# Second attention in one gather-and-scatter phase; edge scores moved into an input phase and beside the layer mixing

## Chip, cores and metric

One core of one Trainium2 chip. The metric is the device time of one execution in microseconds (us). Three runs of the kernel before gave a median of 2971.0 us (2966.25 to 2973.89).

## What is computed

3,125 nodes with 128 features, 50,000 edges sorted by `dst`, 128 attributes per edge. A first graph network of two layers (4 heads, weights by node and edge type) is followed by a mixture of the two layers' outputs and a layer norm. A second network then runs one attention of 8 heads over the same edges. Cut to what the change touches:

```python
edge_index = stack([src, dst]); h = relu(layernorm(x))
x = x + L0(h, src, dst, ...)            # two layers, outputs mixed by softmax(agg_w), layer norm
h = relu(layernorm(x))
# L1(h, edge_index, edge_attr): s, tgt = edge_index
xn = layernorm(h) * g1 + be1
q, k, v = xn @ Wq + bq, xn @ Wk + bk, xn @ Wv + bv
scores = einsum('ehd,ehd->eh', q[s], k[tgt]) / 4 + (edge_attr @ Wc + bc)     # 8 heads
p = softmax of scores over the edges of one tgt
out = zeros.at[s].add(p * v[tgt])
h2 = h + out @ Wo + bo
L1 = h2 + relu(layernorm(h2) @ W1 + b1) @ W2 + b2
```

## The kernel before, in words

Edges lie in 392 tiles of 128 (391 hold real edges), four tiles to a quad, 98 quads; nodes lie in 25 blocks of 128. A program is a row of phases. Each `Phase` has its own buffers and semaphores and ends in a barrier of all engines, so nothing of one phase overlaps the next. Inside a phase every engine runs a list of instructions in order and waits on semaphores. The kernel carries a path for any input (`any_...`) and one for inputs like this one (`window_...`); a word counted from the data (`unordered`) chooses, through `nc.If`. Here the window path runs. Its phases, in order:

- `load`, `order` (`load_inputs`, `count_inversions`): inputs and weights.
- `src_block_0`, `count_src_0`, `crowd`, `rels`, `norm_in` (`digits`, `count_keys`, `count_crowded`, `relation_weights`, `norm_phase`): the block number of each edge's source; how many edges of each of the 25 blocks come in each tile (28 steps: VectorE marks 14 tiles, TensorE sums with a matrix of ones, ScalarE keeps); one scan over all 9,800 counts (L520); the counts are written to DRAM (L441); `unordered`; weights times a factor; the first norm.
- `cols`, `windows`, `tab0`, `stream0`, `stream1`: the two layers, untouched but for the place of one buffer.
- `records` (L378, L385), `late` (L822 to L830): edge columns and late weights are loaded again.
- `src_block_w`, `counts_in` (L465 to L474), `place_w` (`place_keys`, L624 to L688): the rank of every edge among the edges of its source's block, as row number `g.pos` in the message buffer; and in the same loop the edge scores `edge_attr @ Wc + bc`: SyncE loads (L669), TensorE multiplies 448 columns at a time (L658), ScalarE adds the bias (L681) and issues the stores to `tile_rows` (L688).
- `mix` (`mix_layers`, `norm_phase`): mixing and three norms. VectorE does all but the square root of each norm, which ScalarE does (L897).
- `tab2w` (`plain_tables`): q, k, v of all nodes; q goes to the DRAM table `q_tab`.
- `attend` (`attention_scores`): GpSimd gathers the q rows of each tile's sources by one indirect DMA per tile (L2461) into a ring of 7 quads and waits for a slot to be free (`scored`); TensorE expands the k rows from one-hot sheets `oht` (L2509); VectorE multiplies (L2585) and reduces (L2590); a plan by slots (`make_attention_plan`, `side(u)`, four slots per quad) puts the softmax of a group of tiles and the division of `v` by the sums between them. SyncE loads the sheets and clears the message buffer in 51 stores (L2493).
- `spread_values` (`scatter_values`): TensorE expands `v` (L2741), VectorE weighs it (L2755), ScalarE writes the source's number beside it (L2765), GpSimd scatters one tile per indirect DMA to `messages` (L2776) out of a ring of 8 quads.
- `finish` (`finish_blocks`): per block of nodes the messages are loaded, summed by one-hot products, projected, and passed through the feed-forward net.

GpSimd's two loops are, cut:

```python
for q in reversed(range(QUADS)):                       # attend
    pool.wait_ge(scored, place(q + ASK_SLOTS) + 1)
    for t in tiles_of(q): nc.gpsimd.indirect_dma_start(out=ring..., in_=g.q_tab, ...)
for n in range(QUADS):                                 # spread_values
    pool.wait_ge(weighed, n + 1); pool.wait_ge(named, n + 1)
    for t in tiles_of(q): nc.gpsimd.indirect_dma_start(out=g.messages, ..., in_=ring...)
```

## Time and profile before

| | |
|---|---|
| median of 3 runs | 2971.0 us (2966.25 to 2973.89) |
| the profiled execution | 2968.56 us, its span 2966.8 us |
| busy in the span: TensorE, VectorE, GpSimd, ScalarE | 1809, 1672, 1533, 778 us |
| bytes moved | 429.67 MB, 145 GB/s mean |

The span runs from the first to the last instruction of the profiled execution; 1.8 us of its time lie around it. Busy times are sums over phases with different limits, so they have to be read phase by phase: the table of stretches in the rows below does that. Names of buffers carry the phase in front (`place_w_ea` is `ea` of `place_w`); `layer_weights` is a large buffer that later phases use as scratch. PE is TensorE, PEld its weight loads, DVE VectorE, ACT ScalarE, POOL GpSimd, SP SyncE; a q behind the name is the engine's queue of DMA issues.

### The profile page before, as it was taken

What the parts mean: (1) busy time and instruction counts of PE and PEld (TensorE: products, weight loads), DVE (VectorE), ACT (ScalarE), POOL (GpSimd) and SP (SyncE); (2) the same over time, 40 slices, a digit from 0 to 9 for tenths busy, and PEclk for the clock granted to TensorE, in tenths of its full rate; (3) what the DMA queues carried; (4) which work ended last, traced back from release to release, by engine and by line L of the source; (5) the groups of instructions that cost most, each with busy time, mean ns of one, the idle gap of its engine ahead of it and who ended that gap; (6) DMA issues with size and microseconds to landing.
All of it is one profiled execution on the core that took longest, in us unless ns stands there. A gap on an engine that the chain in (4) does not pass through costs nothing. (4 is left out here: it accounts for less than half of the span.)

```text
span 2966.8 us, 43613 instructions
## 1 busy us (share of the span) xinstructions
PE 1809.3 (61%) x14436; PEld 1494.0 (50%) x14437; DVE 1671.8 (56%) x4303; ACT 778.3 (26%) x1782; POOL 1533.4 (52%) x1569
## 2 busy tenths in 40 slices
PE   1297788888776687776538145656545444331498
PEld 0276667776665577765401024555444333321397
DVE  6654666776673677766445866777755111111364
ACT  2132556654432354332126100000000000000022
POOL 0002764656672777777400027777774777777200
PEclk9998889998976788777669575655556555555698
DMA  2034654555552566555357125656554332222353
GB/s 102 17 154 164 188 173 158 170 184 165 159 169 80 177 187 185 172 173 162 93 193 230 47 88 184 201 177 199 180 183 123 99 98 90 87 83 66 132 192 109
DMA packets 204229, 429.67 MB, mean 145 GB/s; under 512 B 41342, under 2 KB 122963, under 8 KB 200179
## 3 DMA queue, kind: packets, MB, share of 16 engines
q1 hardware_dynamic: 132900, 245.57, 24.9%
q0 software_dynamic: 62560, 154.65, 18.3%
q10 hardware_dynamic: 8560, 26.81, 2.3%
q8 instruction: 114, 1.87, 0.3%
q14 instruction: 95, 0.78, 0.1%
HBM read 291.50 MB, written 135.37 MB: 144 GB/s over the span
## 5 line engine op out<-in xcount | busy, mean ns | idle before, releaser
L1981 POOL DMA_INDIRECT stream_ring<-rel_tab,rel_idx x391 | 403.8, 1033 | 494.9 <-POOLq L279 274.1
L2461 POOL DMA_INDIRECT attend_ring<-q_tab,src_idx x391 | 371.4, 950 | 427.7 <-POOLq L279 308.7
L1981 POOL DMA_INDIRECT stream_ring<-next_tab,rel_idx x391 | 382.3, 978 | 169.6 <-issue 116.2
L2776 POOL DMA_INDIRECT messages<-spread_values_ring,pos x391 | 375.6, 961 | 146.7 <-issue 118.2
L2002 PE MATMUL stream_near_rows<-q_parts_window,stream_oht 128*128 128x128 bf16 x3294 | 326.2, 243 | 45.5 <-DVE layer_weights L2124 31.0
L2741 PE MATMUL spread_values_value_rows<-v_parts_w,spread_values_oht 128*128 128x128 bf16 x1647 | 176.5, 294 | 268.8 <-DVE spread_values_ring L2755 258.5
L2002 PEld LDWEIGHTS stream_near_rows<-q_parts_window,stream_oht 128*128 128x128 bf16 x3294 | 264.0, 111 | 76.8 <-issue 51.8
L2741 PEld LDWEIGHTS spread_values_value_rows<-v_parts_w,spread_values_oht 128*128 128x128 bf16 x1647 | 155.4, 136 | 289.7 <-issue 277.9
L2755 DVE TENSOR_TENSOR spread_values_ring<-spread_values_value_rows,probs_w 128x512 f32<-128x512 f32 (+1 forms) x98 | 67.7, 690 | 392.7 <-DMA messages<-spread_values_ring,pos 381.1
L2509 PE MATMUL attend_near_rows<-q_parts_window,attend_oht 128*128 128x128 bf16 x1647 | 200.3, 291 | 50.3 <-DVE layer_weights L2585 39.6
L2040 PE MATMUL stream_sums<-stream_ring,layer_weights 128*128 128x132 f32 x1152 | 195.5, 318 | 13.8 <-DVE stream_ring L2175 11.0
L2040 PE MATMUL stream_sums<-stream_ring,stream_hot 128*128 128x132 f32 x1152 | 182.9, 304 | 26.3 <-DVE stream_ring L2175 12.9
L2175 DVE TENSOR_TENSOR stream_ring<-stream_ring 128x512 f32<-128x512 f32 (+3 forms) x286 | 176.7, 641 | 11.2 <-ACT stream_ring L2269 11.2
L2509 PEld LDWEIGHTS attend_near_rows<-q_parts_window,attend_oht 128*128 128x128 bf16 x1647 | 150.0, 131 | 61.1 <-issue 55.6
L2040 PEld LDWEIGHTS stream_sums<-stream_ring,layer_weights 128*128 128x128 f32 x1152 | 169.9, 222 | 18.8 <-issue 11.3
L2040 PEld LDWEIGHTS stream_sums<-stream_ring,stream_hot 128*128 128x128 f32 x1152 | 157.8, 208 | 32.9 <-issue 20.0
L2906 PE MATMUL finish_sums<-finish_hot,finish_msgs 128*128 128x128 f32 x850 | 109.0, 279 | 72.4 <-DVE finish_hot L2839 72.4
L2906 PEld LDWEIGHTS finish_sums<-finish_hot,finish_msgs 128*128 128x128 f32 x850 | 104.3, 198 | 72.7 <-DVE finish_hot L2839 72.7
L2765 ACT COPY spread_values_ring<-src 128x4 f32<-128x4 f32 (+1 forms) x98 | 18.6, 197 | 446.7 <-DMA messages<-spread_values_ring,pos 441.4
L2691 ACT ACTIVATE layer_weights<-layer_weights 128x128 f32<-128x128 f32 (+10 forms) x42 | 13.0, 309 | 446.7 <-DVE layer_weights L2627 446.7
L2253 ACT COPY stream_oht<-stream_turned_oh 128x512 bf16<-128x512 bf16 (+5 forms) x98 | 74.0, 755 | 173.7 <-PE stream_turned_oh L1994 171.4
L2585 DVE TENSOR_TENSOR layer_weights<-attend_ring,attend_near_rows 128x512 f32<-128x512 f32 (+1 forms) x98 | 66.8, 682 | 72.6 <-DMA attend_ring<-q_tab,src_idx 64.6
(337 smaller groups left out, 3759.0 us busy)
## 6 DMA issues: line engine op xcount, KB each, us to landing
messages<-layer_weights SPq DMA_DIRECT2D x51, 550.0 KB
finish_msgs<-messages SPq DMA_DIRECT2D x25, 1122.0 KB
place_w_ea<-edge_attr SPq DMA_DIRECT2D x56, 448.0 KB
rel_tab<-tab_tab SPq DMA_DIRECT2D x25, 768.0 KB
next_tab<-layer_weights ACTq DMA_DIRECT2D x25, 768.0 KB
stream_ring<-rel_tab,rel_idx POOLq DMA_INDIRECT x391
stream_ring<-next_tab,rel_idx POOLq DMA_INDIRECT x391
attend_ring<-q_tab,src_idx POOLq DMA_INDIRECT x391
```

The costliest lines, as they stand in the source:

```text
L1981: nc.gpsimd.indirect_dma_start(out=ring[:, at_ring(t), 0:2 * D], out_offset=None, in_=tab_in, in_offset=bass.IndirectOffsetOnAxis(ap=g.rel ...
L2002: mm = t_.matmul(near_rows[place(q) % 2][:, at, :], oht[:, place(q) % sheets, k * P:(k + 1) * P], g.q_parts[:, b, a, :], start=(b == block ...
L2040: mm = t_.matmul(sums[c % 2][:, 0:D + HEADS0], hot[:, n % HOTS, t - t0, :], ring[:, at_ring(t), D:ROW], start=(first and t == t0), stop=(f ...
L2175: v.tensor_tensor(rows(1), rows(0), spread(ring[:, at, 2 * D:ROW], 3, D // HEADS0), ALU.mult).then_inc(weighed, 1)
L2253: s.copy(oht[:, place(q) % 2, 0:n * P], turned_oh[:, 0:n * P]).then_inc(copied, 1)
L2461: nc.gpsimd.indirect_dma_start(out=ring[:, at_ring(t), :], out_offset=None, in_=g.q_tab, in_offset=bass.IndirectOffsetOnAxis(ap=g.src_idx[ ...
L2509: mm = t_.matmul(near_rows[place(q) % 2][:, at, :], oht[:, place(q) % SHEETS, k * P:(k + 1) * P], g.q_parts[:, b, a, :], start=(b == block ...
L2585: v.tensor_tensor(prod[:, half, 0:n], ring[:, at:at + n, :], near_rows[half][:, 0:n, :], ALU.mult).then_inc(scored, 1)
L2741: mm = nc.tensor.matmul(value_rows[n % 4][:, t % QUAD, :], oht[:, n % SHEETS, k * P:(k + 1) * P], g.v_parts[:, b, a, :], start=(b == block ...
L2755: v.tensor_tensor(ring[:, slot, 0:c, 0:D].rearrange("p t (h d) -> p t h d", h=HEADS1), value_rows[n % 4][:, 0:c, :].rearrange("p t (h d) - ...
L2776: nc.gpsimd.indirect_dma_start(out=g.messages, out_offset=bass.IndirectOffsetOnAxis(ap=g.pos[:, t:t + 1], axis=0), in_=ring[:, slot, t % Q ...
L2906: mm = t_.matmul(sums[h][:, 0:P], msgs[:, n % LOADED_BLOCKS, t, 0:D], hot[:, h, t, :], start=(t == 0), stop=(t == SRC_TILES - 1))
```

## The change

- `src_block_0`, `count_src_0`, `crowd`, `rels` and `norm_in` become one phase, `prepare`. In it, and in `mix`, the new class `EdgeScores` works through the edge attributes in 98 chunks of 512 columns: 46 in `prepare`, 52 in `mix`. Per chunk: SyncE loads 256 KB (4 slots), TensorE makes one product into one of 2 banks, ScalarE adds the bias into one of 2 rows, SyncE stores the row in two DMAs.
- In `prepare` the first 28 chunks go one by one with the 28 counting steps. SyncE then waits for the scan of the counts before it stores the counts and the rows of later chunks. ScalarE does 12 of the 18 later chunks, then the norm's square root, then 6 more.
- In `mix` SyncE loads `x`, then five tensors that `records` and `late` used to load, then the chunks. ScalarE does 10 chunks, a root, 21, a root, 14, a root, 7.
- `records`, `late`, `src_block_w`, `counts_in` and `place_w` are gone on this path. The ranks of the edges are made in the attention, 16 tiles at a time, the first two chunks of tiles ahead of the first quad, the others beside the scattering.
- `attend` and `spread_values` become one phase. GpSimd does all gathers, waits for the message buffer to be clear, and then does all scatters. The scatter ring (6 quads) lies where the gather ring was, so the first weighing comes behind the last multiply. The message buffer is cleared in 85 stores of 5 rows of 132 numbers per partition, one per quad, in place of 51 with 1,100 numbers in a row per partition.
- The work of slots 392 and later of the attention plan (the last groups' softmax) now runs between the first quads of the scatter half.

```diff
+class EdgeScores:
...
+    def load(self, sp, i):
+        if i < self.chunks():
+            c = self.first + i
+            wait(sp, self.multiplied, i - EDGE_SLOTS + 1)
+            sp.dma_start(self.edges[:, i % EDGE_SLOTS], self.g.ins["edge_attr"][:, c * QUAD * P:(c + 1) * QUAD * P])\
+                .then_inc(self.edges_in[i % EDGE_SLOTS], 16)
...
+        for i in range(first, end):
+            c = self.first + i
+            sp.wait_ge(self.kept, i + 1)
+            for h in range(2):
+                sp.dma_start(self.g.tile_rows[h, c * QUAD:(c + 1) * QUAD].rearrange("t h e -> h t e"),
+                             self.row[h * HEADS0:(h + 1) * HEADS0, i % 2].rearrange("p (t e) -> p t e", e=P)).then_inc(self.rows_out[i % 2], 16)
+            self.load(sp, i + EDGE_SLOTS)
...
+            pe.wait_ge(self.edges_in[i % EDGE_SLOTS], 16 * (i // EDGE_SLOTS + 1))
+            wait(pe, self.kept, i - 1)
+            self.nc.tensor.matmul(self.sums[i % 2][0:HEADS1, :], self.g.wc[:], self.edges[:, i % EDGE_SLOTS], start=True, stop=True)\
+                .then_inc(self.multiplied, 1)
...
+            act.wait_ge(self.multiplied, i + 1)
+            wait(act, self.rows_out[i % 2], 32 * (i // 2))
+            self.nc.scalar.activation(self.row[:, i % 2], self.sums[i % 2][0:HEADS1, :], ACT.Identity, bias=self.g.bc[:]).then_inc(self.kept, 1)
+def prepare_inputs(nc, g, edge_scores):
...
+                edge_scores.transfers(sp, 0, steps)
+                sp.wait_ge(scanned, 2)
                 sp.dma_start(g.counts, at[:, 0:BLOCKS * TILES]).then_inc(sent, 16)
+                sp.dma_start(g.starts, first[:]).then_inc(sent, 16)
+                edge_scores.transfers(sp, steps, edge_scores.chunks())
...
+                for i in range(steps):
+                    act.wait_ge(summed, i + 1)
+                    nc.scalar.copy(counts[:, :, i * CT:(i + 1) * CT].rearrange("p g t -> p t g"),
+                                   tot[i % 2][:, 0:CT * BLOCKS].rearrange("p (t g) -> p t g", g=BLOCKS)).then_inc(kept, 1)
+                    edge_scores.keep(act, 1)
+                left = edge_scores.chunks() - steps
+                edge_scores.keep(act, left * 2 // 3)
+                ln.scalar(act, 1)
+                edge_scores.keep(act, left - left * 2 // 3)
 def norm_phase(...):
                     sp.dma_start(*load).then_inc(ln.loaded, 16)
+                    for to, of in beside:
+                        sp.dma_start(to, of).then_inc(ln.beside, 16)
+                    if edge_scores:
+                        edge_scores.transfers(sp, 0, edge_scores.chunks())
...
+                for n in range(norms):
+                    if edge_scores:
+                        edge_scores.keep(act, kept[n])
+                    ln.scalar(act, 1, n)
+                if edge_scores:
+                    edge_scores.keep(act, edge_scores.chunks() - sum(kept))
 def attention(nc, g, w):        # was attention_scores; GpSimd, behind the gathers:
+                pool.wait_ge(cleared, 16 * ZERO_PIECES)
+                for m in range(QUADS):
...
+                    pool.wait_ge(placed, chunk_of(q) + 1)
+                    pool.wait_ge(weighed, m + 1)
+                    pool.wait_ge(named, m + 1)
...
 # SyncE, per sheet
+                    if 3 <= seq < 3 + ZERO_PIECES:
+                        at = slice((seq - 3) * ZERO_ROWS, (seq - 2) * ZERO_ROWS)
+                        sp.dma_start(to_clear[:, at, :], spread(g.zeros[:], 1, ZERO_ROWS)).then_inc(cleared, 16)
...
 # TensorE, behind the first half
+                for m in range(QUADS):
+                    q, seq = QUADS - 1 - m, QUADS + m
+                    pe.wait_ge(oht_in[seq % SHEETS], 16 * (seq // SHEETS + 1))
+                    pe.wait_ge(divided, BLOCKS - FIRST[q * QUAD])
+                    wait(pe, weighed, m - 1)
+                    for t in tiles_of(q):
+                        expand(seq, q, t, vals[m % 2], g.v_parts)
+                    for j in range(4):
+                        side(SEND_FROM + 4 * m + j)
...
 # VectorE, behind the first half
+                multiply(0)
+                dve.wait_ge(scored, QUADS)
+                v.memset(sent[:, :, :, D + 1:MSG], 0.0).then_inc(padded, 1)
+                for m in range(QUADS):
+                    weigh(m)
+                    if m == 0:
+                        reduce(0)
+                    side(SEND_FROM + 4 * m)
...
 def window_attention(nc, g, out):
+    with EdgeScores(nc, g, "edges_late", EDGES_EARLY, QUADS) as edge_scores:
+        mix_layers(nc, g, "mix", beside=[
+            (g.wqkv[:], g.ins["w_qkv"]), (g.src_idx[:], g.ins["edge_cols"][:, 0:TILES]), (g.wo[:], g.ins["w_o"]), (g.w1[:], g.ins["w_1"]),
+            (g.w2[:], g.ins["w_2"])], edge_scores=edge_scores, kept=(10, 21, 14))
...
-            read_counts(nc, g, before)
-            place_keys(nc, g, BLOCKS, before, "place_w", positions=g.pos, edge_attributes=True, by_tile=True)
-        mix_layers(nc, g, "mix")
```

## Rows read from the trace of the kernel before

**Rows 1.** Stretches of the span, busy time of each engine (stretches cut at phase ends).

```profile
core 0: us, PE busy (x) PEld busy (x) DVE busy (x) ACT busy (x) POOL busy (x), PEclk, DMA share, GB/s
0.00:27.00 27.00, 0.29 (x6) 0.20 (x7) 10.62 (x33) 1.79 (x4) 0.22 (x5) 1.00 0.72 280
27.00:98.00 71.00, 13.19 (x28) 2.91 (x28) 54.24 (x101) 21.34 (x30) 0.00 (x0) 1.00 0.00 1
...
1521.00:1648.00 127.00, 99.26 (x252) 20.73 (x252) 69.23 (x140) 79.20 (x126) 0.00 (x0) 0.96 0.71 215
1648.00:1715.00 67.00, 0.00 (x0) 0.00 (x0) 63.60 (x228) 1.96 (x4) 0.00 (x0) 0.50 0.07 25
...
1759.00:2250.00 491.00, 289.47 (x2705) 245.86 (x2706) 337.56 (x1010) 24.96 (x115) 371.05 (x391) 0.57 0.61 189
...
2278.00:2773.00 495.00, 175.04 (x1637) 154.17 (x1635) 67.10 (x97) 17.77 (x90) 375.60 (x391) 0.53 0.30 89
```

**Rows 2.** Timeline of GpSimd: the first scatter (start, length, idle before it).

```profile
2278.24 0.99 POOL L2776 DMA_INDIRECT messages<-spread_values_ring,pos  x1 [27.91 <-DVE spread_values_ring L2755]
```

**Rows 3.** Timeline, end of `attend` and start of `spread_values`.

```profile
2255.37 0.24 DVE L2634 TENSOR_SCALAR attend_probs_parts<-attend_probs 128x160 bf16<-128x160 f32 x1 [0.61 <-ACT attend_probs L2699]
...
2256.86 0.69 DVE L2585 TENSOR_TENSOR layer_weights<-attend_ring,attend_near_rows 128x512 f32<-128x512 f32 x1
...
2273.66 3.48 SPq L2728 DMA_DIRECT2D spread_values_oht<-by_node_marks  x4
...
2275.64 1.14 PE L2741 MATMUL spread_values_value_rows<-v_parts_w,spread_values_oht 128*128 128x128 bf16 x9 [5.28 <-DMA spread_values_oht<-by_node_marks]
```

**Rows 4.** Timeline, the scan of the counts, a phase start, the first norm.

```profile
54.06 20.58 DVE L520 TENSOR_TENSOR_SCAN before<-before 128x9800 f32<-128x9800 f32 x1 [2.08 <-ACT before L539]
79.53 0.17 DVE L845 TENSOR_SCALAR pri<-pri 128x12 f32<-128x12 f32 x1 [2.77 <-PEq L279]
89.15 0.23 ACT L897 ACTIVATE norm_in_st<-norm_in_st 128x25 f32<-128x25 f32 x1 [5.30 <-DVE norm_in_st L876]
103.71 0.85 DVE L807 SCALAR_TENSOR_TENSOR cols_f<-rec 128x392 f32<-128x392 f32 x1 [5.59 <-PEq L3552]
```

**Rows 5.** Timeline, `place_w`: products and biases of 448 columns, two records a product.

```profile
1524.77 3.90 PE L658 MATMUL place_w_edge_sums<-place_w_ea,wc 128*8 128x448 f32 x5 [2.52 <-DMA place_w_ea<-edge_attr]
...
1582.45 0.68 ACTq L688 DMA_DIRECT2D tile_rows<-place_w_edge_row  x2
...
1583.23 2.18 ACT L681 ACTIVATE place_w_edge_row<-place_w_edge_sums,bc 8x448 f32<-8x448 f32 x4 [0.95 <-PE place_w_edge_sums L658]
...
1585.46 3.17 PE L658 MATMUL place_w_edge_sums<-place_w_ea,wc 128*8 128x448 f32 x8 [1.25 <-ACT place_w_edge_row L681]
...
1587.47 1.28 ACT L681 ACT_TABLE_LOAD   x1 [2.06 <-DMA tile_rows<-place_w_edge_row]
```

**Rows 6.** Timeline, end of `stream1`, `records`, `late`.

```profile
1474.88 0.20 ACT L2291 ACTIVATE stream_warm<-stream_warm 128x1 f32<-128x1 f32 x1
1476.18 0.33 SPq L378 DMA_DIRECT2D records_cols<-edge_cols  x1
...
1483.51 0.51 DVE L828 CAST src_idx<-rec 128x392 int32<-128x392 f32 x1 [1.24 <-PEq L3555]
```

**Rows 7.** Timeline of ScalarE in `mix`: table load, then the three roots.

```profile
1649.23 1.28 ACT L897 ACT_TABLE_LOAD   x1 [4.11 <-PEq L279]
1661.32 0.23 ACT L897 ACTIVATE mix_st<-mix_st 128x25 f32<-128x25 f32 x1 [10.81 <-DVE mix_st L876]
1685.37 0.23 ACT L897 ACTIVATE mix_st<-mix_st 128x25 f32<-128x25 f32 x1 [23.83 <-DVE mix_st L876]
1700.91 0.23 ACT L897 ACTIVATE mix_st<-mix_st 128x25 f32<-128x25 f32 x1 [15.32 <-DVE mix_st L876]
```

**Rows 8.** Timeline: the last scatter of one quad, and ScalarE waiting for its slot.

```profile
2402.26 0.96 POOL L2776 DMA_INDIRECT messages<-spread_values_ring,pos  x1 [0.30 <-issue]
...
2404.89 0.20 ACT L2765 COPY spread_values_ring<-src 128x4 f32<-128x4 f32 x1 [5.05 <-DMA messages<-spread_values_ring,pos]
```

More of the change, by code:

```diff
@@ new lines, in prepare_inputs @@
+def prepare_inputs(nc, g, edge_scores):
+    CT = 2 * CH
+    steps = TILES // CT
+    with Phase(nc, "prepare") as p:
+        keys, before = p.sb("keys", [P, TILES]), p.sb("before", [P, 1 + BLOCKS * TILES])
+        words, blocks = p.sb("words", [P, TILES], I32), p.sb("blocks", [P, TILES], I32)
+        oh = p.sb("oh", [P, 2, CT, BLOCKS], BF16)
+        many, first, total = p.sb("many", [1, BLOCKS]), p.sb("first", [1, BLOCKS]), p.sb("total", [1, 2])
+        tot = [p.ps(f"tot{h}", [P, 512]) for h in range(2)]
+        p.sems.append(g.weights_in)
+        made, marked, summed, kept, scanned, sent = (p.sem(n) for n in ("made", "marked", "summed", "kept", "scanned", "sent"))
+        ln = Norms(nc, p, g)
+        counts = before[:, 1:1 + BLOCKS * TILES].rearrange("p (g t) -> p g t", t=TILES)
@@ L892, in vector, with scalar, norm_phase @@
             ch(v.tensor_scalar_max(out[:], out[:], 0.0))
-    def scalar(self, act, norms):
-        for n in range(norms):
+    def scalar(self, act, norms, first=0):
+        for n in range(first, first + norms):
             act.wait_ge(self.var_ready, n + 1)
             self.nc.scalar.activation(self.st[:, 4, :], self.st[:, 3, :], ACT.Sqrt).then_inc(self.std_ready, 1)
-def norm_phase(nc, g, name, work, norms, load=None):
+def norm_phase(nc, g, name, work, norms, load=None, beside=(), edge_scores=None, kept=()):
     with Phase(nc, name) as p:
@@ L2366, with key_chunk, chunk_of, key_stages @@
 HALVES = 2
[L2367 removed]
 SOFTEN1 = (("scores", 0), ("ends", 1), ("back", 2), ("raise", 3), ("probs", 4))
 SHEETS = 3
+BIASES = 4
 OH_LATE = 2
[L2371 to L2373 removed]
+MSG_SLOTS = 6
+KEY_TILES = 16
+KEY_CHUNKS = -(-TILES // KEY_TILES)
+KEYS_FIRST = 2
+KEYS_AHEAD = 6
+SEND_FROM = 4 * QUADS
+def key_chunk(c):
+    first = (KEY_CHUNKS - 1 - c) * KEY_TILES
+    return first, min(first + KEY_TILES, TILES) - first
+def chunk_of(q):
+    return KEY_CHUNKS - 1 - q * QUAD // KEY_TILES
+def key_stages():
+    at = {}
+    for c in range(KEYS_FIRST, KEY_CHUNKS):
+        first, n = key_chunk(c)
+        m = place((first + n - 1) // QUAD)
+        at.setdefault(m - KEYS_AHEAD, []).append(("mark_keys", c))
+        at.setdefault(m - KEYS_AHEAD + 1, []).append(("place_keys", c))
+    return at
 def make_attention_plan():
@@ new lines, in name_rows @@
+                def name_rows(m):
+                    q, slot = QUADS - 1 - m, m % MSG_SLOTS
+                    n = len(tiles_of(q))
+                    wait(act, scattered[slot], left_from(m))
+                    s.copy(sent[:, slot, 0:n, D], g.src[:, q * QUAD:q * QUAD + n]).then_inc(named, 1)
+                act.wait_ge(ready, 3)
+                for u in range(SEND_FROM):
+                    side(u)
+                act.wait_ge(padded, 1)
+                for m in range(MSG_SLOTS):
+                    name_rows(m)
@@ L2783, in finish_blocks @@
+                for m in range(QUADS):
+                    for j in range(4):
+                        side(SEND_FROM + 4 * m + j)
+                    if m + MSG_SLOTS < QUADS:
+                        name_rows(m + MSG_SLOTS)
+LOADED_BLOCKS = 3
+CLOSE = (("take", 4), ("project", 5), ("root", 6), ("normalise", 7), ("turn_normed", 8), ("open", 9), ("close", 11))
 def finish_blocks(nc, g, out):
```

434 lines of the change are left out of this document (225 added, 209 removed).

## The prediction

> **What bounds the kernel now.** I read the table of stretches first [rows 1]. The barriers cut the time, so each phase has its own bound. From 1759 to 2250 us GpSimd issues 391 gathers and from 2278 to 2773 us 391 scatters: 491/391 = 1.26 us and 495/391 = 1.27 us each, 0.95 of it busy. Beside it TensorE is busy for 289 and 175 us, VectorE for 338 and 67. These two stretches, a third of the span, are GpSimd's, and the change leaves all 782 indirect DMAs where they are. Between them GpSimd waits 27.9 us [rows 2]. The stretch from 1475 to 1715 us has no GpSimd at all: reloading, ranks and edge scores (`place_w`, 127 us at 215 GB/s), then `mix`, where VectorE is busy for 63.6 of 67 us and TensorE and the DMA queues do nothing [rows 1]. From 27 to 98 us TensorE and the DMA queues are idle too (13.2 us of PE, 1 GB/s). So there is cover for edge scores in both places; the question is whether 98 chunks fit under 71 + 66 us.
>
> **Sum against.** The profiled execution took 2968.6 us, 2.4 below the median of 2971.0. All working is on its timeline.
>
> **Part 1, the attention as one phase.** The two halves keep their 1.26 us per tile. What goes is the gap. Before, VectorE reaches its last multiply at 2256.86, behind the work of slot 392 from 2255.37 [rows 3]. In the change that multiply stands ahead of slot 392, at about 2255.4. Then come the multiply (0.69), a small memset (0.15), the first weighing (0.69, same shape) and a wake-up: first scatter at 2257, 7 us behind the last gather's end at 2250.3 (2278.24 less 27.91) [rows 2]. VectorE and TensorE then owe the last groups' softmax, formerly 2257 to 2272, in their queues ahead of the second and third weighing. Each quad buys 5 us of scattering, so I charge 2 us of stall twice. The gap becomes 11 us: **-17 us** (bounds -21 and 0). The ranks of the first two chunks of tiles now delay TensorE's start by three small loads (2.0 us from issue to first use, 2273.66 to 2275.64 [rows 3]) and some 15 short VectorE operations, about 12 us in all. The seven free ring slots cover them, 28 gathers or 35 us; without that cover they cost 12. The finer clearing moves the same 28.7 MB (25 x 17 x 128 rows of 528 bytes) in the first half, where the DMA engines are 61% busy; scatters of equal 528-byte pieces run in the second half at a share of 30% [rows 1]. I charge nothing; were GpSimd held up by 2% it would cost 10.
>
> **Part 2, what goes after `stream1`.** It ends at 1475.1, `mix` starts at 1649.2 [rows 6, 7]. What is left between is one exit barrier (1.2 us, the idle at 1483.51 [rows 6]) and the branch with its barriers (5.6 us, the idle at 103.71 [rows 4]), so `mix` starts at 1481.9: **-167 us**. The moved loads (1.0 MB) ride in `mix`.
>
> **Part 3, the period T of an edge chunk.** This decides the result. Three loops compete.
> - *Product.* 448 columns took 2 x 3.90/5 = 1.56 us at a granted clock of 0.50 and 2 x 3.17/8 = 0.79 us at 1.00 [rows 5]. For 512: 1.78 or 0.91 us. At T = 1.8 TensorE is half busy. The first attention stretch was 59% busy and had a mean clock of 0.57, near 1.2 GHz [rows 1], so I expect the slow level much of the time.
> - *Load.* 256 KB at 215 GB/s [rows 1]: 1.2 us.
> - *Row.* There are two rows. ScalarE may write chunk i+2 only when the two stores of chunk i have landed. No row of before shows such a store from SyncE. The chain is: wake 0.1, issue 0.34, issue 0.34 (0.68 for two [rows 5]), landing, wake 0.1, bias 0.62 (2.18/4 x 512/448 [rows 5]). For the landing the nearest row is the scatter: issued by 2403.22, slot free at 2404.89, so 1.7 us [rows 8]. The upper bound is a store of the same tensor under full load: issue over at 1583.13, its buffer free by 1587.47, 4.3 us [rows 5]. Sum with 1.7: 3.2 us for two chunks. SyncE also puts a 256 KB load into the same queue just ahead of each store; I add 0.4 of its 1.2 us. (3.2 + 0.4)/2 = **1.8 us**.
>
> The bounds for T are 1.3 (`place_w` worked off the same 98 chunks in 127 us [rows 1]) and 2.9 (landing 4.3: 5.8/2).
> The Trainium skill (DMA: Bandwidth & Descriptors, Anatomy of one DMA — SWDGE (gpsimd) path) gives a DMA a fixed 2.0 us plus its bytes over 436 GB/s; by that estimate T is 1.6 and the total 18 us less. Its Bandwidth section calls transfers under 64 KB descriptor-dominated, which speaks against this change: the row stores shrink from 28 KB to 8 KB each.
>
> **Part 4, `prepare` (old 27 to 98.1).** A counting step also has ScalarE's copy (21.34/30 = 0.71 [rows 1]) and TensorE's counting product (13.19/28 = 0.47): slow-clock TensorE would need 2.25 us, so I take 2.0. First bias done at 33.2 (load 3.0, product 1.8, bias 0.6 from 27.8); the 28th count kept at 33.2 + 26 x 2.0 + 0.7 = 86. The scan takes 20.6 [rows 4]: 107. It began at 54 before. **The wait that is added:** SyncE stores nothing from chunk 28 on until the scan is over, and ScalarE, after filling both rows, stops at chunk 30 for 20 us. Behind it in ScalarE's queue stand the rest of the 12 chunks and then the root of the norm. Chunk 30 is kept at 107 + 0.6 (counts, starts) + 0.7 + 1.7 + 0.7 = 110.7, chunk 39 at 110.7 + 9 x 1.8 = 127. VectorE has asked for the root at about 107 + 1.2 + 6.5 = 115 (the old root came 6.5 us behind the weight products, 79.53 + 2.1 + 1.0 to 89.15 [rows 4]) and waits 12 us. Root 0.25 and a table load 1.3 [rows 7]: 128.4. Rest of the norm 9.0 (89.15 to 98.1 [rows 4]): 137. The last 6 chunks: 128.4 + 10.8 + 2.5 for the store = 142. So `prepare` ends 44 us later than the norm did, and reading `unordered` (2.77 against 1.0 for an ordinary phase change [rows 4]) now lies behind it: **+46 us**. The two weight products (2 us) hide in the counting.
>
> **Part 5, `mix` (old 65.7 us, 1649.2 to 1714.9).** Ahead of the first chunk SyncE has six loads, 2.6 MB; at the 280 GB/s of the start [rows 1] that is 9.4 us and 3.5 of issue and landing: chunk 0 is in at +13, kept at +15.5, the 10th at +31.7. The first root was asked for at +12.1 [rows 7], so VectorE waits 20 us. 21 chunks more: 32 + 38 = +70; VectorE was ready at 32 + 24.1 = 56. 14 more: +95.5. Rest of VectorE (1700.9 to 1714.9) 14: +110; last 7 chunks and store +111. With one or two table loads 113: **+47 us** over 65.7. Bounds: T 1.3 gives +22, T 2.9 gives +103.
>
> **Sum.** 2968.6 - 17 - 167 + 46 + 47 = **2877 us**; beside the median 2880. One us of T is worth 26 (counting) + 15 (rest of `prepare`) + 51 (`mix`) = 92 us.
>
> **Rivals.**
> 1. *The rows are not the limit; chunks run at 1.3 us, counting steps at 1.5.* For it: `place_w` did this rate with more on ScalarE. Against: it had rows four times as long per store. 2880 - 13 - 7 - 26 = 2834. Chance 0.27.
> 2. *Row stores land late: slower than before.* One queue carries load, load, load, store. If a store waits for all loads ahead of it, T is 2.9 and the total 2880 + 101 = 2981. It turns slower than before from T = 2.8, and by over 0.3% (about what a measurement of this kernel can tell from no change, 9 us) from 2.9. Against it: at that T the loads take 1.2 of 2.9 us and leave the queue empty. Chance 0.04.
> The Trainium skill (DMA: Bandwidth & Descriptors, Latency and other measured facts) puts HBM access at 0.2 us on average and 2 us at high load; that would lengthen the landing and so feed this rival.
> 3. *The scatter half no longer keeps GpSimd fed:* VectorE and TensorE now do ranks beside it and the ring has 6 quads, not 8. Before, they waited for slots, busy 67 and 175 of 495 us [rows 1]; a slot comes free 1.7 us after its last scatter [rows 8], so 20 us of lead remain. If it does fail, at 5.5 us a quad instead of 5.06, the half takes 43 us more: 2923. Chance 0.09.
> 4. The ranks or the clearing arrive late at one point: within 15 us of the forecast, counted there. That the removed phases would still run is excluded by the diff.
>
> **Numbers.** Forecast 0.57, rival 1 0.27, rival 3 0.09, rival 2 0.04, the rest 0.03 among milder mixtures. The forecast's own range is T 1.6 to 2.1, 2862 to 2908. Taking in rival 1 and part of rival 3: 2828 to 2925. Faster by over 0.3%: 0.95; within it 0.01; slower 0.04.
>
> **What would show it.** In the profile after: GpSimd's idle between last gather and first scatter near 7 us, with short stalls in the next two quads; stores of `tile_rows` at a spacing of 1.8 us, ScalarE's waits put down to DMA of `tile_rows`; a hole of some 20 us in ScalarE and SyncE beside the scan; VectorE waiting 12 us for the root in `prepare` and 20, 14 and 10 us in `mix`; `prepare` about 114 us long, `mix` 113. If the spacing is near 1.3, or the waits of ScalarE end at TensorE, part 3 is wrong; if GpSimd idles by more than 0.3 us per DMA in the second half, part 1 is.

## The result and the profile after

The kernel after takes 2856.5 us (median of 4 runs, 2853.1 to 2859.4) against 2971.9 for the kernel before beside it: ratio 0.9614, 95% interval [0.9597, 0.9631]. That is 115 us less where 91 were forecast. The profiled execution took 2859.4 us, its span is 2857.6.

GpSimd's indirect DMAs cut both spans at the same places. These are the one-line summaries of its gathers and scatters, before (first fence) and after (second); the two times are the starts of the first and of the last.

```profile
L1981 POOL DMA_INDIRECT stream_ring<-rel_tab,rel_idx x391: 941/949/3227, 274.6 to 898.3; - x196
L1981 POOL DMA_INDIRECT stream_ring<-next_tab,rel_idx x391: 942/949/2043, 950.0 to 1450.3; - x196
L2461 POOL DMA_INDIRECT attend_ring<-q_tab,src_idx x391: 942/947/1102, 1760.0 to 2249.4; - x196
L2776 POOL DMA_INDIRECT messages<-spread_values_ring,pos x391: 955/962/987, 2278.2 to 2771.7; - x196
```

```profile
L2058 POOL DMA_INDIRECT stream_ring<-rel_tab,rel_idx x391: 942/946/3225, 304.7 to 927.7; - x196
L2058 POOL DMA_INDIRECT stream_ring<-next_tab,rel_idx x391: 942/946/2047, 979.3 to 1486.0; - x196
L2579 POOL DMA_INDIRECT attend_ring<-q_tab,src_idx x391: 940/944/1202, 1660.7 to 2149.8; - x196
L2590 POOL DMA_INDIRECT messages<-attend_ring,pos x391: 954/958/1257, 2158.8 to 2660.2; - x196
```

Taken apart by them, in us:

| stretch | before | after | change | forecast |
|---|---|---|---|---|
| start to the first gather of `stream0` | 274.6 | 304.7 | +30.1 | +46 |
| to the last gather of `stream1` | 1175.7 | 1181.3 | +5.6 | 0 |
| to the first gather of the attention | 309.7 | 174.7 | -135.0 | -167 + 47 = -120 |
| to the first scatter | 518.2 | 498.1 | -20.1 | -21 |
| to the last scatter | 493.5 | 501.4 | +7.9 | +4 |
| to the end | 195.1 | 197.4 | +2.3 | 0 |
| sum | | | -109.2 | -91 |

The stretches of the kernel after that answer to [rows 1]: `prepare`, `mix`, the gathers, the gap with the first quads, the rest of the scatters.

```profile
core 0: us, PE busy (x) PEld busy (x) DVE busy (x) ACT busy (x) POOL busy (x), PEclk, DMA share, GB/s
28.00:125.00 97.00, 57.15 (x120) 7.52 (x120) 54.10 (x102) 50.42 (x76) 0.00 (x0) 0.89 0.47 133
...
1517.00:1614.00 97.00, 55.06 (x104) 5.49 (x104) 63.62 (x228) 38.10 (x57) 0.00 (x0) 0.92 0.61 177
...
1662.00:2150.00 488.00, 285.31 (x2702) 240.21 (x2703) 339.59 (x1013) 24.91 (x115) 369.29 (x390) 0.59 0.70 191
2150.00:2182.00 32.00, 19.84 (x173) 14.90 (x173) 21.38 (x74) 3.31 (x20) 12.06 (x13) 0.52 0.19 58
2182.00:2640.00 458.00, 208.05 (x1621) 151.57 (x1618) 103.20 (x184) 17.77 (x90) 347.33 (x363) 0.56 0.30 91
```

In `mix` VectorE still works 63.6 us, as before, but the phase is 97 us long: some 32 us of it are waits. The timeline of `prepare` shows where such waits come from (columns: start, length, engine, line; in brackets the idle time ahead and what ended it):

```profile
75.24 20.58 DVE L528 TENSOR_TENSOR_SCAN prepare_before<-prepare_before 128x9800 f32<-128x9800 f32 x1 [2.52 <-ACT prepare_before L553]
...
96.05 0.23 SPq L504 DMA_DIRECT2D counts<-prepare_before  x1
96.33 0.25 SPq L505 DMA_DIRECT2D starts<-prepare_first  x1
96.63 1.30 SPq L456 DMA_DIRECT2D tile_rows<-edges_early_row  x2
...
99.44 0.68 ACT L480 ACTIVATE edges_early_row<-edges_early_sums,bc 8x512 f32<-8x512 f32 x1 [20.43 <-DMA tile_rows<-edges_early_row]
...
116.17 0.23 ACT L959 ACTIVATE prepare_st<-prepare_st 128x25 f32<-128x25 f32 x1
...
116.43 0.31 DVE L941 RECIPROCAL prepare_st<-prepare_st 128x25 f32<-128x25 f32 x1 [12.81 <-ACT prepare_st L959]
...
132.04 0.85 DVE L887 SCALAR_TENSOR_TENSOR cols_f<-rec 128x392 f32<-128x392 f32 x1 [6.90 <-PEq L3702]
```

The chain reads downward: the scan runs until 95.8, SyncE can then store the counts and only after them the row of chunk 28, ScalarE gets a free row after 20.4 us, does its ten chunks, computes the root, and VectorE has waited 12.8 us for it. And `mix`: SyncE's start, one turn of a row buffer in the steady state, and the three waits for a root.

```profile
1516.96 0.34 SPq L973 DMA_DIRECT2D layer_weights<-x  x1
...
1521.71 1.90 SPq L444 DMA_DIRECT2D edges_late_edges<-edge_attr  x4
...
1529.70 0.68 ACT L480 ACTIVATE edges_late_row<-edges_late_sums,bc 8x512 f32<-8x512 f32 x1 [11.46 <-PE edges_late_sums L470]
...
1535.68 0.68 ACT L480 ACTIVATE edges_late_row<-edges_late_sums,bc 8x512 f32<-8x512 f32 x1 [0.99 <-DMA tile_rows<-edges_late_row]
1536.38 0.59 SPq L456 DMA_DIRECT2D tile_rows<-edges_late_row  x2
...
1538.55 1.03 PE L470 MATMUL edges_late_sums<-edges_late_edges,wc 128*8 128x512 f32 x2 [0.54 <-DMA edges_late_edges<-edge_attr]
...
1538.94 0.68 ACT L480 ACTIVATE edges_late_row<-edges_late_sums,bc 8x512 f32<-8x512 f32 x1 [1.03 <-DMA tile_rows<-edges_late_row]
...
1546.06 0.31 DVE L941 RECIPROCAL mix_st<-mix_st 128x25 f32<-128x25 f32 x1 [17.02 <-ACT mix_st L959]
...
1578.35 0.31 DVE L941 RECIPROCAL mix_st<-mix_st 128x25 f32<-128x25 f32 x1 [8.53 <-ACT mix_st L959]
...
1600.03 0.31 DVE L941 RECIPROCAL mix_st<-mix_st 128x25 f32<-128x25 f32 x1 [6.42 <-ACT mix_st L959]
```

A row that is written from 1535.68 on is free for chunk i+2 at 1538.94, 3.26 us later: bias 0.68, two issues 0.59, and 1.97 from the last issue to the next bias. Two rows make 1.6 us a chunk; ScalarE's waits end at a store of `tile_rows`. TensorE shows what that store lands behind: its product at 1538.55 was released by the load that SyncE had issued just ahead of the store, and the row came free 0.39 us after it. Of the 30 waits of ScalarE for a row between 1530 and 1612 us, 20 end 0.38 to 0.42 us behind a product that a load released.

The end of the gathers and the first scatters, GpSimd only, against the 27.91 us of [rows 2]:

```profile
2149.75 0.94 POOL L2579 DMA_INDIRECT attend_ring<-q_tab,src_idx  x1 [0.30 <-issue]
2158.81 1.02 POOL L2590 DMA_INDIRECT messages<-attend_ring,pos  x1 [8.12 <-DVE attend_ring L2780]
...
2166.68 0.96 POOL L2590 DMA_INDIRECT messages<-attend_ring,pos  x1 [4.16 <-issue]
...
2176.35 0.96 POOL L2590 DMA_INDIRECT messages<-attend_ring,pos  x1 [4.92 <-issue]
```

### The profile page after: what moved, and what is told of

Read it like the earlier page. It is cut to its first block and busy times, and to the rows that moved or that the text cites. A ratio compares the mean times of both kernels' runs of the same rounds, so it can differ in the third digit from the quotient of the medians.

```text
span 2857.6 us, 42814 instructions
## 1 busy us (share of the span) xinstructions
PE 1850.8 (65%) x14455; PEld 1485.2 (52%) x14456; DVE 1630.7 (57%) x4258; ACT 764.2 (27%) x1755; POOL 1539.2 (54%) x1569
## 5 line engine op out<-in xcount | busy, mean ns | idle before, releaser
L2058 POOL DMA_INDIRECT stream_ring<-next_tab,rel_idx x391 | 388.8, 994 | 169.5 <-issue 115.7
L2590 POOL DMA_INDIRECT messages<-attend_ring,pos x391 | 375.0, 959 | 135.5 <-issue 126.5
L2638 PE MATMUL attend_vals<-v_parts_w,attend_oht 128*128 128x128 bf16 x1647 | 175.3, 294 | 163.8 <-DVE attend_ring L2780 162.2
L2780 DVE TENSOR_TENSOR attend_ring<-attend_vals,probs_w 128x512 f32<-128x512 f32 (+1 forms) x98 | 67.6, 690 | 353.7 <-DMA messages<-attend_ring,pos 340.7
L2638 PEld LDWEIGHTS attend_vals<-v_parts_w,attend_oht 128*128 128x128 bf16 x1647 | 155.7, 136 | 209.0 <-issue 207.3
L2916 ACT COPY attend_ring<-src 128x4 f32<-128x4 f32 (+1 forms) x98 | 18.8, 197 | 449.5 <-DMA messages<-attend_ring,pos 449.3
L2201 DVE TENSOR_TENSOR layer_weights<-stream_ring,stream_near_rows 128x512 f32<-128x512 f32 (+1 forms) x98 | 66.8, 682 | 81.0 <-DMA stream_ring<-next_tab,rel_idx 41.5
```

The costliest lines, as they stand in the source:

```text
L2058: nc.gpsimd.indirect_dma_start(out=ring[:, at_ring(t), 0:2 * D], out_offset=None, in_=tab_in, in_offset=bass.IndirectOffsetOnAxis(ap=g.rel ...
L2201: v.tensor_tensor(prod[:, half, 0:n], ring[:, at:at + n, D:2 * D], near_rows[half][:, 0:n, :], ALU.mult)\
L2590: nc.gpsimd.indirect_dma_start(out=g.messages, out_offset=bass.IndirectOffsetOnAxis(ap=g.pos[:, t:t + 1], axis=0), in_=sent[:, slot, t % Q ...
L2638: mm = t_.matmul(rows[:, at, :], oht[:, seq % SHEETS, k * P:(k + 1) * P], parts[:, b, a, :], start=(b == blocks[0] and a == 0), stop=(b == ...
L2780: v.tensor_tensor(sent[:, slot, 0:n, 0:D].rearrange("p t (h d) -> p t h d", h=HEADS1), vals[m % 2][:, 0:n, :].rearrange("p t (h d) -> p t ...
```

## The experiments

All but the two combinations at the end are the kernel after with one edit, so the measure is the ratio to the kernel before beside the 0.961 of the kernel after; phases are read from the traces. The edits are shown cut.

**E5, the kernel after again.**

> The kernel after itself, unchanged, beside the others of this group. Its profiled run showed 506.7 us from the first to the last gather of the second layer's stream, against 500.3 before the change and 500.2 to 505.5 in three runs of the experiments so far, in a phase that the change leaves alone. Theory (that is scatter between executions): this profile shows another value in 500 to 507, and the ratio to the kernel before stays within 0.2% of 0.9614. Rival (the change slows the stream phases by 6 us): 506 to 507 again.

Ratio 0.9610 [0.9596, 0.9623]. Its stretches are 304.9, 1173.5, 173.7, 496.9, 502.0, 197.5 us. From the first to the last gather of `stream1` it is 500.9 us; the thirteen profiles of the kernel after and its variants scatter from 500.2 to 506.7. So the +5.6 us of the table are scatter of one execution, and the other stretches took 109.2 + 5.6 = 115 us off. The other five stretches repeat within 1.2 us.

**What sets the period of a chunk (E1, E6, E7, E10, E12).** E1 has four row buffers, E6 eight edge buffers, E7 both, E10 a single row buffer, E12 the edge loads in another queue.

```diff
-EDGE_SLOTS = 4
+EDGE_SLOTS = 8                                # E6, E7
+ROW_SLOTS = 4                                 # E1, E7; 1 in E10
-        self.row = p.sb("row", [HEADS1, 2, QUAD * P])
+        self.row = p.sb("row", [HEADS1, ROW_SLOTS, QUAD * P])
-            wait(act, self.rows_out[i % 2], 32 * (i // 2))
+            wait(act, self.rows_out[i % ROW_SLOTS], 32 * (i // ROW_SLOTS))
```

> Four row buffers for the edge scores instead of two; nothing else differs from the kernel after. Theory (the loop of bias, row store and its landing sets the period of a chunk, 1.6 us with two buffers): with four the loop allows 0.8 us, and the next limit takes over, the loads: 262 KB at the 215 GB/s that the old phase drew is 1.2 us, close to the product and its wake-up (0.9 to 1.0 us). The mixing has 52 chunks, so 52 x 0.4 = 21 us less there; in the preparation 28 counting steps at 0.35 us less give 10 us, and the 12 chunks ahead of the root give 5 more. Expected about 2820 us against 2856.5 for the kernel after (2810 to 2835). Rival (the loads or TensorE set the period already): within 3 us of 2856.5, with ScalarE's waits put down to the product instead of the store.

> Eight edge buffers instead of four, still two row buffers; nothing else differs from the kernel after. Theory (with two row buffers the loop of bias, store and landing sets the period, 1.62 us in the mixing, and the loads are only the next limit behind it): no change, within 3 us of the kernel after, the first to the last bias of the mixing still about 82 us. Rival (the loads' latency sets the period in the kernel after too): 8 us or more gained.

> Four row buffers and eight edge buffers; nothing else differs from the kernel after. With four row buffers alone the period of the mixing fell from 1.62 to 1.40 us and the wait in front of the product was a load. Theory (four loads in flight, each about 5 us from its issue to the product behind it, set 1.40): with eight the period falls to what SyncE's three issues (0.95 us and a wake-up) and the product with its two wake-ups (about 1.1 us) allow, 1.15 us; 52 x 0.25 = 13 us less in the mixing than with four rows alone, and 3 to 6 in the preparation: ratio to before about 0.950 (four rows alone 0.956). Rival (the 16 DMA engines or TensorE are full at 1.40): ratio 0.956 as with four rows alone.

> One row buffer instead of two; nothing else differs from the kernel after. Theory (the period of a chunk is the whole loop of bias, two stores, landing and wake-ups divided by the row buffers): the loop is 2 x 1.62 = 3.2 us, so the period is 3.2 us in the mixing, which takes 52 x 1.6 = 83 us more, and the preparation takes 28 x 1.6 + 10 x 1.6 = 61 to 70 us more: 2995 to 3010 us. Rival (the store's landing overlaps more than that, or queues less with fewer in flight): period 2.2 to 2.7 us, 2900 to 2960 us.

The period is taken from the first to the last of the 52 biases of `mix`, the stops for roots included:

| | rows, edge buffers | period us | ratio to before |
|---|---|---|---|
| after | 2, 4 | 1.58 | 0.9614 [0.9597, 0.9631] |
| E10 | 1, 4 | 2.53 | one run, 2944.9 us |
| E6 | 2, 8 | 1.54 | 0.9617 [0.9603, 0.963] |
| E1 | 4, 4 | 1.40 | 0.9562 [0.9549, 0.9575] |
| E7 | 4, 8 | 1.14 | 0.9508 [0.9492, 0.9524] |

Eight edge buffers alone do nothing, four rows alone take 15 us off, both together 30. So the row loop is the limit in the kernel after, and the loads stand right behind it. E1 gained less than half of the 36 us that I expected, in `prepare` 4.4 us of 15 (its first gather comes at 300.3 us). In `mix` the next limit was nearer than the 1.2 us of its bandwidth: TensorE now waited for a load (ScalarE's waits end at TensorE, TensorE's at `edge_attr`):

```profile
1533.52 0.68 ACT L481 ACTIVATE edges_late_row<-edges_late_sums,bc 8x512 f32<-8x512 f32 x1 [0.41 <-PE edges_late_sums L471]
...
1534.14 1.02 PE L471 MATMUL edges_late_sums<-edges_late_edges,wc 128*8 128x512 f32 x2 [0.66 <-DMA edges_late_edges<-edge_attr]
```

E7 came out as expected (1.15 us and 0.950). In it VectorE waits in `mix` for the first root alone, and finds the next two on time; the phase is 78 us long and the DMA engines carry 218 GB/s:

```profile
1522.41 0.31 DVE L942 RECIPROCAL mix_st<-mix_st 128x25 f32<-128x25 f32 x1 [12.72 <-ACT mix_st L960]
1546.45 0.31 DVE L942 RECIPROCAL mix_st<-mix_st 128x25 f32<-128x25 f32 x1 [0.29 <-ACT mix_st L960]
1562.00 0.31 DVE L942 RECIPROCAL mix_st<-mix_st 128x25 f32<-128x25 f32 x1 [0.29 <-ACT mix_st L960]
```

E10 missed too, in a telling way, and its rival was right: with one buffer the whole loop takes 2.53 us, not 3.2.

```profile
1569.75 0.68 ACT L481 ACTIVATE edges_late_row<-edges_late_sums,bc 8x512 f32<-8x512 f32 x1 [1.87 <-DMA tile_rows<-edges_late_row]
1570.45 0.59 SPq L457 DMA_DIRECT2D tile_rows<-edges_late_row  x2
...
1571.09 0.36 SPq L445 DMA_DIRECT2D edges_late_edges<-edge_attr  x1
...
1572.28 0.68 ACT L481 ACTIVATE edges_late_row<-edges_late_sums,bc 8x512 f32<-8x512 f32 x1 [1.85 <-DMA tile_rows<-edges_late_row]
```

Bias 0.68, issues 0.59 and then 1.24 to the next bias, where the kernel after has 1.97. The difference, 0.7 us, comes with the pace: at 104 GB/s (E10's biases) the store lands in 1.24, at 166 GB/s (those of the kernel after) in 1.97. It could also come from having two rows on their way instead of one. The end of `mix` in E5, the kernel after unchanged, speaks against that:

```profile
1596.99 0.68 ACT L480 ACTIVATE edges_late_row<-edges_late_sums,bc 8x512 f32<-8x512 f32 x1 [1.15 <-DMA tile_rows<-edges_late_row]
...
1598.23 1.02 PE L470 MATMUL edges_late_sums<-edges_late_edges,wc 128*8 128x512 f32 x2 [0.61 <-DMA edges_late_edges<-edge_attr]
...
1599.51 0.68 ACT L480 ACTIVATE edges_late_row<-edges_late_sums,bc 8x512 f32<-8x512 f32 x1 [0.20 <-DMA tile_rows<-edges_late_row]
```

The last load has landed by 1598.23. The row written at 1596.99 has its two stores issued by 1598.28 (bias 0.68, 0.02 between, issues 0.59) and is free at 1599.51, 1.23 us later, with two rows in use. So I put the 0.7 us down to the loads. Is it the place in SyncE's queue behind a load, or the shared DMA engines? E12 asks:

```diff
+            @block.gpsimd
+            def _(pool):
+                for i in range(edge_scores.chunks()): edge_scores.load(pool, i)
-        if first == 0:                                     # in transfers(sp, ...)
-            for i in range(EDGE_SLOTS): self.load(sp, i)
...
-            self.load(sp, i + EDGE_SLOTS)
```

> The edge loads are issued from GpSimd's queue instead of SyncE's; two row buffers, four edge buffers, the same chunks and roots as the kernel after. With one row buffer the loop of a chunk took 2.52 us, half of which is 1.26, yet two row buffers gave 1.62. Theory (the 262 KB load that SyncE issues behind each pair of row stores stands in its queue ahead of the next pair, and delays their landing by 0.6 to 0.7 us): without the loads in SyncE's queue the store lands as with one buffer, and the period falls to about 1.3 us unless GpSimd's loads come later: 52 x 0.3 = 16 us less in the mixing, about 10 less in the preparation, ratio about 0.953. Rival (the load and the stores share the 16 DMA engines, whichever queue they come from): period 1.6 us again, ratio 0.960 to 0.963; and if GpSimd's issues are slow to reach the engines, the product waits for the loads and it is slower than the kernel after.

Ratio 0.966 [0.9646, 0.9674], period 1.74 us: slower than with the loads in SyncE's queue. ScalarE's waits still end at the stores, though no load stands ahead of them in their queue any more:

```profile
1572.62 0.68 ACT L476 ACTIVATE edges_late_row<-edges_late_sums,bc 8x512 f32<-8x512 f32 x1 [1.30 <-DMA tile_rows<-edges_late_row]
1574.61 0.68 ACT L476 ACTIVATE edges_late_row<-edges_late_sums,bc 8x512 f32<-8x512 f32 x1 [1.31 <-DMA tile_rows<-edges_late_row]
1576.21 0.68 ACT L476 ACTIVATE edges_late_row<-edges_late_sums,bc 8x512 f32<-8x512 f32 x1 [0.92 <-DMA tile_rows<-edges_late_row]
```

So a store is held up without any load in its own queue, and taking the loads out of SyncE's queue gains nothing. The Trainium skill (DMA: Bandwidth & Descriptors, Queues, rings and completion order) says why it can be so: the write that completes a DMA lands only after every earlier write of the same DMA engine, across its queues. E12 agrees with it, and so do the rows that come free 0.4 us behind a load. How much of the 0.7 us the order within SyncE's queue makes by itself stays open, since E12 changed more than the queue: while the biases of `mix` run, its loads go as packets of 4096 bytes that take 0.23 us each, those of the kernel after as packets of 2048 bytes and 0.12 us. That the longer packets make the 0.16 us by which E12 is slower than the kernel after is a guess that no run tests.

**E2, the added wait in SyncE's queue.**

```diff
-                edge_scores.transfers(sp, 0, steps)
+                edge_scores.transfers(sp, 0, edge_scores.chunks())
                 sp.wait_ge(scanned, 2)
                 sp.dma_start(g.counts, ...)
                 sp.dma_start(g.starts, ...)
-                edge_scores.transfers(sp, steps, edge_scores.chunks())
```

> SyncE stores the counts and the starts behind the last edge transfer of the preparation, instead of ahead of chunk 28's, so no row store waits for the scan; nothing else differs from the kernel after. Theory (the added wait in the middle of SyncE's transfers stops ScalarE for 20.4 us and so makes VectorE wait 12.8 us for the root): the hole is gone, ScalarE reaches the root before VectorE asks for it, and the preparation is 12 to 13 us shorter: 2844 us. Rival (the root is late because of the 12 chunks themselves, whatever SyncE does, or the scan's VectorE time slows the chunks): under 4 us gained, 2853 or more.

Ratio 0.9593 [0.958, 0.9607], 5 to 6 us better than the kernel after, where 12 were expected, and the intervals overlap; in the trace the first gather of `stream0` comes 8.2 us earlier. VectorE in `prepare`:

```profile
104.87 0.31 DVE L940 RECIPROCAL prepare_st<-prepare_st 128x25 f32<-128x25 f32 x1 [0.29 <-ACT prepare_st L958]
...
123.45 0.85 DVE L886 SCALAR_TENSOR_TENSOR cols_f<-rec 128x392 f32<-128x392 f32 x1 [9.87 <-PEq L3701]
```

The wait for the root went from 12.81 to 0.29 us, as the theory has it, and VectorE ends 11.6 us earlier; 3.0 of them are given back at the barrier (9.87 against 6.90), where SyncE now has the last rows, then the counts and their landing. I had not counted what is late next.

**E3, the first loads of `mix`.** The four first edge loads are issued ahead of the other six.

```diff
+                    if edge_scores:
+                        for i in range(EDGE_SLOTS): edge_scores.load(sp, i)   # and not again in transfers
                     sp.dma_start(*load).then_inc(ln.loaded, 16)
                     for to, of in beside:
                         sp.dma_start(to, of).then_inc(ln.beside, 16)
```

> In the mixing the first four edge loads are issued ahead of x and the four loads of weights and indices, instead of behind them; nothing else differs from the kernel after. Theory (the first product comes 10.8 us after the phase starts, of which 4.8 us are SyncE issuing the other loads and the rest the landing behind them, and all 52 chunks follow from it): products start 5 to 7 us earlier and so does the end of the mixing, 2850 us. Rival (the transfers share the 16 engines, so that the order of issue matters little, or VectorE's own work ends the phase): within 2 us of 2856.5.

Ratio 0.9613 [0.96, 0.9627]: no gain. The first product does start early, and ScalarE keeps two chunks, but then both rows are full and their stores wait for x and the weights:

```profile
1513.88 0.68 ACT L481 ACTIVATE edges_late_row<-edges_late_sums,bc 8x512 f32<-8x512 f32 x1 [4.02 <-PE edges_late_sums L471]
1515.59 0.68 ACT L481 ACTIVATE edges_late_row<-edges_late_sums,bc 8x512 f32<-8x512 f32 x1 [1.03 <-PE edges_late_sums L471]
1523.39 1.49 ACT L481 ACTIVATE edges_late_row<-edges_late_sums,bc 8x512 f32<-8x512 f32 x2 [7.12 <-DMA tile_rows<-edges_late_row]
```

**E4, the two stalls of GpSimd.**

```diff
+                expand_values(0)
                 for m in range(QUADS):
-                    expand_values(m)              # the products of the values, as in the kernel after
+                    if m + 1 < QUADS: expand_values(m + 1)
                     for j in range(4):
                         side(SEND_FROM + 4 * m + j)
```

> In the scatter half TensorE expands the values of quad m+1 ahead of the softmax steps of place m instead of behind them; nothing else differs from the kernel after. Theory (the two stalls of GpSimd, 4.2 and 4.9 us before the second and third quad, come from TensorE's order: the products of the values stand in line behind softmax steps that wait for VectorE): both stalls go, 8 us less: 2848 us. Rival (the softmax and the division of the next block set when the values can be expanded, whatever the order): under 3 us, 2854 or more.

Ratio 0.96 [0.9587, 0.9613], not to be told from the kernel after by itself. In the trace the scatters take 497.1 us instead of 501.4 to 502.9 in the kernels without this edit, so 4 to 6 us are gained, half of what I expected: GpSimd's idles ahead of the second and third quad are 2.98 and 1.17 us instead of 4.16 and 4.92. TensorE's order was over half of the stalls; VectorE's softmax steps ahead of its own weighing are my guess for the rest, which no run tests.

**E9, all softmax first.** TensorE, VectorE and ScalarE do every slot that is left ahead of the first scatter.

```diff
+                for u in range(SEND_FROM, last_slot + 1):  # on TensorE, VectorE and ScalarE
+                    side(u)
                 for m in range(QUADS):
-                    for j in range(4): side(SEND_FROM + 4 * m + j)
```

> In the merged attention phase all the softmax steps that are left when the gathers end are done ahead of the first scatter, instead of between the first quads; nothing else differs from the kernel after. Theory (the steps between the quads cost GpSimd its two stalls, 8.5 us together, and doing them first costs about as much in front of the first scatter): first scatter 16 to 20 us behind the last gather's start instead of 8 to 9, the scatters 494 us instead of 501.5, the whole within 3 us of the kernel after: ratio about 0.961. Rival (the interleaving is what the merge brings): 8 us or more lost, ratio 0.964 or more.

Ratio 0.9646 [0.9632, 0.966]: about 10 us slower than the kernel after. The rival was right.

```profile
2169.23 0.98 POOL L2590 DMA_INDIRECT messages<-attend_ring,pos  x1 [24.45 <-DVE attend_ring L2780]
```

24.45 us of gap and scatters of 494.1 us, against 8.1 and 501.4. The gap is nearly that of the two old phases (27.9). So one phase in place of two, without the interleaving, brings 3.5 us; what the merge brings is that scatters run while the last groups are still being softened.

**E8 and E11, what helped together.** Four rows, eight edge buffers, E4's order, the counts stored from GpSimd's queue, x and the weights loaded behind a few chunks of `mix`, and another split of chunks and roots.

```diff
-EDGES_EARLY = 46                              # kept=(10, 21, 14)
+EDGES_EARLY = 56                              # kept=(6, 18, 10) in E8; 54, (5, 14, 12) in E11
+                    edge_scores.transfers(sp, 0, 8)   # 5 in E11; then x and the weights, then the rest
+                pool.dma_start(g.counts, at[:, 0:BLOCKS * TILES]).then_inc(sent, 16)
+                pool.dma_start(g.starts, first[:]).then_inc(sent, 16)
```

> All that helped together, and the split chosen anew: four row buffers, eight edge buffers, counts and starts stored from GpSimd's queue, x and the weights loaded behind the eighth chunk of the mixing, values expanded one quad ahead, 56 chunks in the preparation instead of 46, and the roots of the mixing behind 6, 24 and 34 of its 42 chunks. Theory (everything that the change still pays for the edge scores is ScalarE arriving late at a root, and chunks at 1.2 us fit beside VectorE's own work): the preparation ends 18 to 20 us earlier than in the kernel after, the mixing takes about 68 us instead of 97, the scatters start 4 us less late: 50 us less, ratio to before about 0.944 (2802 us where before is 2967). Rival (the transfers of 262 KB a chunk do not go below 1.4 us beside the other loads): the preparation gains 8, the mixing 12, ratio about 0.953.

Ratio 0.9459 [0.9444, 0.9473], 2807.0 us, close to what was expected. VectorE waits 1.9, 4.6 and 0.3 us in `mix`. One stop shows again what E3 showed: the block of x and weights, now behind the eighth chunk, holds up the rows for 10 us.

```profile
1518.25 0.68 ACT L481 ACTIVATE edges_late_row<-edges_late_sums,bc 8x512 f32<-8x512 f32 x1 [9.64 <-DMA tile_rows<-edges_late_row]
```

> As the combination before, with 54 chunks in the preparation instead of 56, x and the weights loaded behind the fifth chunk of the mixing instead of the eighth, and the roots behind 5, 19 and 31 of its 44 chunks instead of 6, 24 and 34 of 42. Theory (the block of x and weights stops the row stores for 10 us wherever it stands, and a split that leaves those 10 us free ahead of the second root hides it): VectorE's waits of 1.9 and 4.6 us in the mixing go, the preparation's end falls by 2 us with its last row stores, 1 us comes back in the tail of the mixing: 6 us less than the combination before, ratio about 0.944. Rival (the tail of the mixing, 13 chunks behind the last root, now ends it): no gain, ratio 0.946.

Ratio 0.9442 [0.9427, 0.9458], 2805.5 us: the intervals overlap. In the trace the waits of `mix` went to 0.3, 0.6 and 0.3 us and the stretch from the last gather of `stream1` to the attention fell from 150.5 to 145.6; `prepare` did not get shorter (9.6 us at its barrier). It has the lowest median of all, 1.8% under the kernel after by the ratios, but is not told apart from E8.

## Why the prediction was right, and where it was off

The median of 2856.5 lies in the range of 2828 to 2925 and on the side given 0.95; the likeliest time was 24 us too high. The forecast's own band, 2862 to 2908 for T from 1.6 to 2.1, was missed by over 5 us: the result lies between it and rival 1's 2834. By its own parts:

- **Part 1, attention.** The first scatter came 8.1 us behind the last gather, forecast 7. The two stalls cost 3.9 and 4.6 us above the usual 0.3, forecast 2 each. Charged -17, measured -20.1 + 7.9 = -12: the stalls were under-sized by half, since the five us of scattering per quad do not cover softmax steps that pass between three engines. E9 shows that the step as such (scatters beside the rest of the softmax) was the right one. The hidden prologue and the finer clearing cost nothing: the gathers take 489.1 us, before 489.4, at a DMA share of 0.70 instead of 0.61. Rival 3 did not happen: past the third quad scatters go at 1.26 us each.
- **Part 2, removal.** `mix` starts 6.0 us after `stream1`'s end, forecast 6.8: right.
- **Part 3, the period.** The mechanism held: ScalarE waits for row stores, E6 and E1 show that these rows and no load or product set it. The size was off: 1.58 us in `mix` and (114.18 - 99.44)/9 = 1.64 in `prepare`, forecast 1.8. The mis-sized term is the chain of 3.2 us: unhindered it is 2.53 (E10), because a small store lands in 1.2 us, not in the 1.7 of a scatter, which was my nearest row [rows 8]. The 0.4 us for the load ahead in the queue was too low and wrongly placed: beside loads the loop takes 3.2, 0.7 more, and E12 shows that loads of another queue hold the stores up too. The two errors partly cancel, so that 1.8 came as near as it did is in part luck. By the Trainium skill (DMA: Bandwidth & Descriptors, Anatomy of one DMA — SWDGE (gpsimd) path) the estimate had been a period of 1.6, and 1.58 was measured. That section is on DMAs that GpSimd issues, these stores are SyncE's: from first issue to reuse the kernel after shows 2.56 us and E10 1.83, and its fixed 2.0 lies between the two without standing for either.
- **The clock** was expected at its slow level. It was granted 0.89 in `prepare` and 0.92 in `mix`, near 2.4 GHz; a chunk's product took 55.06/52 = 1.06 us, well inside the period. At the slow level it would not fit: the prediction's own price there is 1.78 us, which fills the 1.8 of the forecast (it called TensorE half busy, true at the fast level alone) and is more than the 1.58 measured; in E10, at a mean granted clock of 0.68, single products took up to 1.87 us. With the slow level that it expected, TensorE would, by that price, have held the period near 1.8. So the forecast had the clock wrong. In T that does not show; in the counting steps it is part 4's 11 us.
- **Part 4, `prepare`.** The shape was right throughout: a hole of 20.43 us in ScalarE (forecast 20), 12.81 us of VectorE for the root (forecast 12). E2 shows it by taking it away. The size was off in the counting step, 2.0 forecast, (75.42 - 33.09)/27 = 1.57 measured: I had priced it by a slow TensorE. That is 11 us. The shorter period gives 1 to 2 us more, and the last chunks, which I put behind the norm, ran beside it: 5 us. Together 18 of the difference between +46 and the +28.3 at which the next phase starts (132.04 against 103.71 [rows 4]).
- **Part 5, `mix`.** First bias at +12.7 (forecast ended +15.5, so it was 2 us early), waits of 17.0, 8.5 and 6.4 us (20, 14, 10), end at +96.7 (113). 52 chunks times 0.22 us are 11 us of the 16; the start and the tail are the rest.
- **Rival 1** (1.3 us and 1.5 us steps) had one number nearly right, the counting steps' 1.57, but not its reason: ScalarE waits for rows there too (0.28 us ahead of the bias at 75.42). The chunks went below 1.3 only in E7, with the buffers it has. Rival 2's late stores exist as a direction (1.97 against 1.24 us under load), but far below the 4.3 us that it needed.

## What to carry to other kernels

Work moved beside an engine's own is free only while that engine's small services (here a square root of 0.2 us) do not stand behind it in a queue: count what is queued ahead of each such service, and time it by the whole loop of a buffer, from write to landed store. Two buffers mean half that loop per item; price the landing by a row of the same kind and size, and expect it to grow when large loads share the DMA engines, here by over half. When one limit is lifted, look for the next before sizing the gain: four row buffers alone gave half of what four rows and eight loads gave together.

## What the runs showed that I had not expected

- A small store's landing depends on the loads beside it: 1.24 us at 104 GB/s, 1.97 us at 166 GB/s and 1.23 us once the last load has landed (E5), and moving the large loads to another queue made the period worse (1.74 against 1.58 us).
- 2.6 MB of plain loads issued ahead of small stores hold ScalarE up for 7 to 10 us: 7.12 us in E3, 9.64 in E8, 8.89 in E11.
- One phase in place of two, with all softmax still ahead of the first scatter, took only 3.5 of the 28 us of the gap (E9).
- From the last scatter to the end took 200.5 to 200.6 us in the three kernels with four rows and eight edge buffers (E7, E8, E11) and 197.4 to 198.7 in the ten other profiles of the kernel after and its variants, in a phase that none of them touches. Why is open.
